# Storing the turned values of a row one row later, on SyncE's queue

### What does this kernel compute?

```python
xn = group_norm(x)                                   # 32 groups, per image
q, k, v = split(xn @ qkv_w.T + qkv_b)
idx = top_k(pool(q) @ pool(k), 4)                    # 49 regions of 64 pixels
attn = softmax(q * SCALE @ k[idx].T)                 # per region and head, 64 x 256
o = attn @ v[idx]                                    # 8 heads of 32
lepe = depthwise3x3(v, lepe_w) + lepe_b
out = x + (o + lepe) @ out_w.T + out_b
```

### What does the change do?

In the loop over steps on SyncE, the stores move. Before, the row of steps 1 to 5 of an image is stored at the end of its own step, in the place of region 6, and that of step 0 in the place of region 0 of the next step. After, the rows of steps 0 to 5 are all stored in the next step, in the place of region 1, behind the gathers issued there (those of the step's region 3). The last row of an image is stored in its own step in the place of region 4, as before.

```diff
--- before.py
+++ after.py
@@ -471,12 +471,10 @@
                         store_values(kv)
                     if is_region(r + 2):
                         select_values(r + 2)
-                    if rc == 0 and rr == 1 and is_row(kv - 1):
+                    if rc == 1 and rr and is_row(kv - 1):
                         store_values(kv - 1)
                     if rc == 1 and rr == LAST and is_row(kv):
                         load_index(kv // NWIN)
-                    if rc == 6 and rr not in (0, LAST) and is_row(kv):
-                        store_values(kv)
             for i in range(2):
                 sp.wait_ge(out_stored[i], 16 * (ROWS // 2))
             for i in range(LATE_SETS):
```

### What does the profiler show before the change?

How to read it: one execution, slowest core, us unless ns; L and a number is a source line. 1 busy time by engine, 2 the same in 40 slices (tenths; PEclk the granted TensorE clock), 3 DMA queues, 4 the chain that set the end, 5 groups by cost and what they waited for, 6 DMA issues and landing times.

```text
span 1789.8 us, 73643 instructions
## 1 busy us (share of the span) xinstructions
PE 1636.2 (91%) x26568; PEld 1377.4 (77%) x26568; DVE 1530.6 (86%) x2951; ACT 1383.9 (77%) x4401; POOL 1052.2 (59%) x2548
## 2 busy tenths in 40 slices
PE   5999999999999899899999999899899999999897
PEld 4877777887778777777777788788787878777676
DVE  6589888899889889888888889899898888889895
ACT  2488778888778788788888788788787888877674
POOL 3256556566566565655565566556556666577664
PEclk9999999999999999999999999999999999999998
DMA  5233434343434343344444444434343334366555
GB/s 200 77 97 120 126 103 139 108 149 117 127 113 137 107 149 115 116 123 122 126 119 129 123 126 121 125 107 151 105 127 102 115 103 129 113 203 196 196 185 191
DMA packets 164632, 234.43 MB, mean 131 GB/s; under 512 B 19232, under 2 KB 146912, under 8 KB 164272
## 3 DMA queue, kind: packets, MB, share of 16 engines
q1 hardware_dynamic: 141408, 129.71, 24.7%
q0 software_dynamic: 22864, 100.02, 16.7%
HBM read 166.80 MB, written 62.85 MB: 128 GB/s over the span
## 4 chain that ended last, share of the span: by engine, by line
PE 61%; DVE 11%; issue 10%; ACT 9%; POOL 4%; DMA 2%; SPq 2%; POOLq 1%; ACTq 0%; DVEq 0%
PE chunk_bank L1124 20%; PE pt_bank L1240 10%; PE s_bank L1218 10%; ACT probs L744 7%; PE o_bank L1258 6%; DVE neg_max L959 5%; PE o_bank L1240 4%; PE chunk_bank L1138 3%; DVE lepe L846 2%; PE o_bank L1266 2%; POOL k_sel L502 2%; PE chunk_bank L1166 2%; PE chunk_bank L1151 1%; POOL lepe L514 1%; DMA v_sel<-v_dram 1%
## 5 line engine op out<-in xcount | busy, mean ns | idle before, releaser
L744 ACT ACTIVATE probs<-s_bank,neg_max 128x256 f32<-128x256 f32 x1568 | 734.0, 483 | 240.7 <-DVE neg_max L959 240.7
L502 POOL COPY k_sel<-k_all 128x128 f32 x1568 | 397.1, 302 | 512.4 <-PE s_bank L1218 421.9
L959 DVE TENSOR_REDUCE neg_max<-s_bank 128x2 f32<-128x512 f32 x784 | 486.8, 682 | 161.2 <-PE s_bank L1218 160.6
L846 DVE SCALAR_TENSOR_TENSOR lepe<-v_band,taps,lepe 128x448 f32<-128x448 f32 x896 | 621.3, 743 | 0.0
L1124 PE MATMUL chunk_bank<-xn,wqkv 128*128 128x224 f32 x2544 | 588.9, 357 | 29.0 <-ACT v_stage L711 13.4
L1124 PEld LDWEIGHTS chunk_bank<-xn,wqkv 128*128 128x128 f32 x2544 | 439.7, 192 | 40.9 <-issue 37.2
L754 ACT COPY probs_t<-pt_bank 128x512 f32<-128x512 f32 x611 | 364.5, 597 | 81.8 <-PE pt_bank L1240 79.3
L1240 PE MATMUL pt_bank<-ident,probs 128*128 128x128 f32 x2444 | 375.9, 276 | 22.4 <-ACT probs L744 13.3
L1240 PEld LDWEIGHTS pt_bank<-ident,probs 128*128 128x128 f32 x2444 | 281.4, 141 | 98.7 <-issue 69.4
L514 POOL TENSOR_TENSOR lepe<-o_norm,lepe 128x128 f32<-128x128 f32 x392 | 263.8, 692 | 150.7 <-DVE o_norm L982 147.3
L744 ACT ACTIVATION_READ_ACCUMULATOR probs<-s_bank,neg_max 128x1 f32 x1568 | 332.1, 212 | 0.0
(11 more groups left out here) (81 smaller groups left out, 1442.6 us busy)
## 6 DMA issues: line engine op xcount, KB each, us to landing
v_sel<-v_dram SPq DMA_DIRECT2D x1568, 64.0 KB
xn<-x_dram POOLq DMA_DIRECT2D x56, 448.0 KB, 4.9
v_dram<-v_stage SPq DMA_DIRECT2D x112, 224.0 KB
resid<-x_dram POOLq DMA_DIRECT2D x31, 448.0 KB, 4.6
out_dram<-resid POOLq DMA_DIRECT2D x31, 448.0 KB, 5.6
spill<-lepe POOLq DMA_DIRECT2D x25, 448.0 KB, 3.6
xn<-spill POOLq DMA_DIRECT2D x25, 448.0 KB, 5.5
resid<-x_dram POOLq DMA_DIRECT2D x25, 224.0 KB, 3.3
```

What stands on the lines that cost most here:

```text
L502: last = pool.tensor_copy(k_sel[:, r % K_SLOTS, :, RT * j:RT * (j + 1)], k_all[:, b % 2, :, bass.ds(reg[j] * RT, RT)])
L744: act.activation(probs[:, 2 * (j % 2) + i, :], s_bank[:, u, KEYS * at:KEYS * (at + 1)], ACT.Exp, bias=neg_max[:, h % 2, col:col + 1], accu ...
L846: ins = dve.scalar_tensor_tensor(row, v_band[:, n % BANDS, k, t // 3:t // 3 + RS, t % 3:t % 3 + W], taps[:, k, t:t + 1], row, ALU.mult, AL ...
L959: dve.tensor_reduce(neg_max[:, h % 2, 2 * j:2 * j + 2], scored, AX.X, ALU.max, negate=True).then_inc(max_done, 1)
```

### How long did it take before?

| | before |
|---|---|
| median of 3 runs | 1795.88 us (1792.58 to 1802.46) |
| profiled execution, time | 1792.81 us |
| profiled execution, span | 1789.8 us |
| PE busy | 1636.2 us (91%) |
| DVE / ACT / POOL busy | 1530.6 / 1383.9 / 1052.2 us |
| DMA | 234.43 MB, mean 131 GB/s |
| chain that ended last | PE 61%, DVE 11%, issue 10%, ACT 9%, POOL 4%, DMA 2%, SPq 2% |

### Did it help?

Run time stayed within half a per cent, down by 0.46%.

The changed kernel takes 1790.57 us (median of 7 runs, 1781.98 to 1791.54), the kernel before 1796.52 us beside it (7 runs). The ratio is 0.9954, with a 95% interval of 0.9932 to 0.9976: faster by a little under half a per cent. The profiled execution of the changed kernel took 1781.98 us, the fastest of its executions, and that of before 1792.81 us, so the two traces lie further apart (9.6 us in span) than the medians (6.0 us).

What follows compares the result with a forecast made beforehand. The prediction took PE, busy 91% of the span, to bound the loop. It counted a fifth of 18.0 us of longer waits at attend, 4 us: 1796 less 4 gives 1792 us, range 1780 to 1802.

Steps and rivals of the forecast that it cites:

- the wait for the copy: SyncE's wait at L377 for turned values, 29.8 us in 23 waits; removal gives 1.3 us for each store that waited.
- the two stores' issue: SyncE's issuing of a row's two value stores, 0.86 us, claimed to be moved by the change, not removed.
- SyncE's slack: SyncE in the loop, claimed to have little slack: a pair of regions lasts about 8 us, its eight gathers need 6.7 us.
- the longer stops at attend: PE's idle time at L1258 put on issue, 18.0 us in 19 waits up to 2.5 us, possibly gathers that came late.
- The fifth of 18.0 us: Share of PE's longer waits at L1258 counted as gained, 4 us, since gathers start up to 16 us ahead of use.
- The case for slower: Stores beside GpSimd's row load delay gathers; attend waits 0.4 us in some 48 rows, 19 us: 1815 us; chance of slower 0.12.

### Why the time was right and the reason for it wrong

**The main cause.** The kernel gained 0.46% (ratio 0.9954, 0.9932 to 0.9976; 1796.52 to 1790.57 us) because SyncE's store of a row's values (two DMAs, 448 KB) no longer goes out together with GpSimd's store of an output row (448 KB). Before, 21 of 49 value stores were issued within 1 us of a row store; after, none within 3 us. Where the two go out together, the DMA packets that bring PE's next instructions can start later, and PE, the bound of the loop, runs dry. At 211 us of the kernel before such a packet started with PE already inside the attend that it was to feed, and PE stood 2.25 us; at the same instruction of the changed kernel it stood 0.59 us. A second such pair, at 1123 and 1122 us, is 2.29 against 0.65 us. Over the run PE's stops behind such packets sum to 42.5 us before and 37.1 us after. These 5.4 us, of which the two pairs give 3.3, are of one execution each, and the two lie 9.6 us apart in span; 3.4 us of the rest is PE's busy time, longer before by the half-speed clock.

What shows that the meeting is the cause is a set of kernels in which it and SyncE's wait were changed apart. With the wait for the copy put back alone the gain stayed (ratio 0.9949, 0.9926 to 0.9973). With the value stores and their wait as before, and GpSimd's row store moved two regions on instead, most of the gain came too (0.9966, 0.9949 to 0.9983). With the row store moved beside the stores' new place the ratio was 0.998 (0.996 to 0.9999), where two gains of their own would have given 0.992.

How the meeting costs its time is shown only in part. The two long stops went with it: 0.61 and 0.65 us with the wait put back, 0.87 and 0.92 us with the row store moved away instead. But a kernel that kept most stores in the old place and left out the wait, so that the value store went out 1.07 us ahead of the row store instead of 0.28 us, gained as well (0.9970, 0.9951 to 0.999) with the stops still 2.24 and 1.47 us. About half of the gains comes with a higher mean granted clock (0.9949 before, 0.9963 to 0.9968 in the four kernels just told of). The clock fell right behind stops of PE in the traces, so it may be a consequence of them, but no run separates the two. And whether it is the stores' bytes or something else of the two issues stays open, since doubling the value store also made SyncE's issuing part of the chain of waits.

**Where the prediction held.** It named 1792 us, 4 us less than before, and a range of 1780 to 1802; measured were 1790.57 us, 6.0 us less. It had PE as the bound, nothing added by the move, and the two stores' issue moved and not removed: all so.

**Where it failed: SyncE's slack.** It read SyncE's queue as nearly full, and the removed wait for the copy as lag taken from the gathers. It overstated that wait: 13.7 us of the 29.8 us in the stretch went, since 16.1 us belong to the last row of each image, which the change leaves. And what went came back: the wait for attend rose by 13.3 us at the next gather, so that SyncE waited 124.0 us before and 123.6 us after. A queue that still waits for its consumer has slack, however closely its issues stand.

**Where it failed: the longer stops at attend.** It took the idle time at attend that the trace puts on "issue" (18.0 us in 19 stops on PE) for value gathers that might have come late. From 200 to 1550 us of the kernel before, the issue of no region's last gather ended less than 5.28 us before the region's first matmul at attend (the median is 11.3 us), and none landed less than 3.4 us before it. What stands there is PE waiting for its own instructions: the stop can fall between two matmuls that need no semaphore, the 58th and 59th of 64. Of the 13 stops of over 0.3 us, 12 end 0.8 to 2.2 us after the end of an instruction packet. The changed kernel has as many stops (19), of 15.8 us. The fifth of 18.0 us that made up the forecast's 4 us was thus a number near the truth for a cause that wasn't there: the forecast time was right by luck. It also had no term for what else of PE's idle time went, nor for the clock.

**The case for slower.** The forecast feared that the stores in the new place, near GpSimd's row load, would hold up the gathers behind them, for 1815 us. They don't meet a large write there: no value store of the changed kernel is issued within 3 us of a row store, and its gathers are as early as before (their issue ends a median of 11.2 us ahead of the region's first matmul). Nothing of the 1815 us came about.

**The instruction packets.** The trace has 214 packets and 3.51 MB on the instruction queue that PE's stops follow, 16,384 bytes each. PE's 53136 matmuls and weight loads are 248 for each packet, and three stops in a row of the kernel before (at 603.0, 611.4 and 620.7 us) lie 124 matmuls apart, 248 with their weight loads: the stops stand where one packet's instructions end. The Trainium skill, "Runtime: NRT & Kernel Launch", section "Instruction fetch mechanics", has each engine fetch its instructions over a DMA queue of its own, in 16 KiB blocks of 256, and calls the cost of crossing a block mostly hidden. The size and the number agree with the trace. Hidden the cost is for most packets (from 220 to 1560 us some 33 of 168 were followed by a stop of over 0.3 us), but not for those behind the 42.5 us of stops, and there the measurement decides. What held the late packets, a late request or others in their DMA engine, no run here shows.

### What carries over to other kernels?

When an engine that is the bound stops in the midst of work without a semaphore and the trace says "issue", look at the instruction queue's packets in that stretch and at which large transfers were issued just before. It is worth trying to spread large DMAs of different engines over the loop, a value store here and a row store there: the same bytes cost 0.3 to 0.5% less apart here. Removing a wait of the issuing engine can act by shifting when its DMA goes out. To tell a wait from a place, put back each alone: with the wait put back the gain stayed, which the two traces alone couldn't say. And compare the granted clock of the executions before a gain of half a per cent is put down to one thing.

### What did the hardware show that was not expected?

- PE's instruction packets matter at this density of instructions (26568 matmuls and as many weight loads in 1790 us): after a stop PE resumes a median of 1.44 us after the packet's end, and 26 to 33 stops of over 0.3 us stand in 1340 us of the loop in every kernel, 26 to 34 us together. Most of that isn't the meeting of the stores: 26.3 us are still there in the changed kernel.
- A packet itself takes 0.88 to 1.8 us, with a median of 0.96 to 1.06 us in every kernel. In the two pairs told of above it took the same or a little less in the kernel before (0.92 against 0.99 us, and 0.96 us in both); it was its start that moved, which made the stops 1.66 and 1.64 us longer.
- PE's busy time for the same 26568 matmuls ran from 1632.8 to 1643.8 us in the eight traces. The least stands with one half-speed stretch of 3.41 us, the most with seven.
